# The three projections of a transformer layer in one stage, and four filter products per group of edges, on one core

## The chip, the cores and the metric

The kernel runs on 1 core of one Trainium2 chip. The metric is device time of one execution in microseconds (us); lower is better. A core has five engines that run programs of their own and meet through semaphores: TensorE (PE, its weight loads PEld), VectorE (DVE), ScalarE (ACT), GpSimd (POOL) and SyncE (SP), which issues most of the transfers.

## The reference

A graph network of two parts over 10,000 nodes with 512 features and 10,000 edges (src, dst), all in float32. Both parts work on `relu(layernorm(x))` and are added to x. What the change touches:

```python
# part L0, E = 10000 edges, F = 32, R = 20
ssp = lambda x: softplus(x) - LOG2
h   = ssp(f_ij @ W1 + b1)
Wij = (h @ W2 + b2) * rcut_ij[:, None]          # the filters, 4 of 6 groups of F are needed
...                                             # products of filters and gathered node rows,
agg = segment_sum(edge, idx_i, n)               # summed by node (idx_i = src)

# part L1, two layers, D = 512, H = 8 heads
for l in range(2):
    q = ((x @ Wq[l].T + bq[l]) * scaling).reshape(n, H, DH)
    k = (x @ Wk[l].T).reshape(n, H, DH)
    v = (x @ Wv[l].T).reshape(n, H, DH)
    scores = einsum('ehd,ehd->eh', q[dst], k[src])
    ...                                         # softmax over the edges of a target
    agg = segment_sum(w[:, :, None] * v[src], dst, n)
    attn = agg @ Wo[l].T + bo[l]
    x = batchnorm(x + attn)
    x = batchnorm(x + relu(x @ W1.T + b1) @ W2.T + b2)
```

## The kernel before, in words

**Shape of the work.** Nodes and edges are cut into 80 tiles (TILES) of 125 rows (PARTS); four tiles make a group, 20 groups. The node features stand transposed in SBUF as xT: 128 partitions, KC = 4 chunks of channels, 10,000 columns. A stage (`chip.stage()`) is one or more `nc.Block()`s; at the end of a stage all engines meet at a barrier.

**Projections (`project`, from L1382).** It is called three times a layer, each time as a stage of its own: queries (with bias), keys, values. A float32 product is made of three products of a fast type: both operands are split in a high part (a copy that rounds) and a low part (what is left). The first block loads the weights `w_raw` (128 x 4 x 512, 1 MB) in one transfer, ScalarE makes `w_high` of it (L1416), VectorE `w_low`. The second block runs over the tiles. ScalarE splits x (`x_high`, L1483) and evicts each PSUM bank into one of two buffers `row` (L1493), VectorE makes `x_low` (L1547), TensorE does 12 products of 125x128 by 128x512 a tile into one of four banks (L1592), SP stores each row tile to DRAM (L62, two DMAs: ROWS_DMA = 32). For queries and keys STEP is 2: one split has the columns of two tiles (250 x 4 = 1000 elements a partition); for values STEP is 1. In ScalarE's program a tile is evicted first, then x is split for a tile ahead, once the tile that used that buffer is done. A row buffer may be overwritten when its store has landed (`row_out`).

What runs beside it: in the queries GpSimd adds the bias row (L1539), and in the second layer VectorE normalises xT in place, four operations of 250 columns a step (L1552), two steps ahead of the split, and ScalarE's split waits for it. In the keys GpSimd gathers the queries of the edges' targets (`q_on_way`, three buffers, L1526) and SP stores them to `q_of_edge`. In the values (`scores_and_softmax`) SP loads those rows back, GpSimd gathers key rows by src (`k_rows<-k,src_i`, L1633), and VectorE multiplies both and reduces to the scores (`on_vector_tile`, L1652 on); in VectorE's program the split of tile t + 1 stands ahead of the score of tile t.

**Edges (`l0_edges`, L524 on).** For each of 20 groups TensorE does: `hidden_of(g + 2)` (W1), `filters(g + 1)`, `sums(g)`, then the work on positions (`count_group`: transposes, `look_up`, counts). For the filters ssp(h) is the sum of two parts: `hidden` = relu with a row of ones for the bias (33 rows), and `mag` (32 rows), the logarithm. `filters` (L654 on) does two products a tile into one bank psW, L661 with `hidden` and the next line with `mag`, each with the same weights w2, eight a group. `sums` (L671) adds the products of the edges by node with eight products. The look-up (L702) reads the ranks of earlier edges into one of two banks psG (psG<-xT in the rows); VectorE takes them (L918, the tile names are those of buffers that share the space of xT). GpSimd gathers node rows for the edges and scatters the sums to `agg_l` with indirect DMAs (L980). The position work is spread by two tables: beside groups 0 to 9 two groups each are counted (COUNTED), beside groups 10 to 19 two or three each are ranked (RANKED), with one look-up each.

**Start.** A setup block loads the weights of L0 (11 transfers on one semaphore) and computes the vector weights from them. Names used below from other stages: L2178 splits a 128 x 512 weight, L2317 is TensorE's product of the feed-forward part.

## Time and profile before

| | us |
|---|---|
| three timed runs | 3860.9 (median), 3861.99, 3853.57 |
| profiled execution, its own time | 3846.83 |
| its span | 3844.9 |
| TensorE busy | 2936.0 (76%), 12808 products |
| VectorE, ScalarE, GpSimd busy | 1974.7 (51%), 1547.5 (40%), 1660.8 (43%) |
| mean granted clock of TensorE | 0.853 of full |
| L1592, the projections' products, x5760 | 773.3 + 763.4 + 761.6 |
| idle of TensorE ahead of them | 157.8 |

Rows of the grouped view have: line, engine, operation, out<-in, count, busy time and mean of one, idle time before and what ended it. Rows of a timeline have: start in us from the start of the span, length in us, engine, line, operation, out<-in, partitions x elements; in brackets, how long the engine had stood before and what it waited for. xN is a run of N such instructions shown as one. "DVEq" is the engine's own sequencer (a wait instruction), "issue" a time in which it waited for nothing that is shown.

### The profile page before, as it was taken

The page shows a single profiled execution, that of the slowest core. Times are in us where ns is not written, and L with a number is a line of the kernel's source. Part 1 is how long each engine was busy: PE and PEld are TensorE (multiplying, and loading weights), DVE is VectorE, ACT ScalarE, POOL GpSimd, SP SyncE. Part 2 cuts the span into 40 slices and gives each one's busy share as a digit, 9 for nine tenths or more (in the row PEclk, how much of TensorE's full clock was granted, in tenths as well). Part 3 has the DMA queues.
Part 4 walks back from the last instruction along what each step waited for, and adds up shares of the span by engine and source line. Part 5 has one row for each costly group of instructions (what it writes and reads, how often), then busy time and mean ns, then how long its engine had stood idle before and what let it go on. Part 6 is the DMA issues. An engine that isn't in the chain of part 4 may idle for free. (4 is left out here: it accounts for less than half of the span.)

```text
span 3844.9 us, 56522 instructions
## 1 busy us (share of the span) xinstructions
PE 2936.0 (76%) x12808; PEld 2231.2 (58%) x12808; DVE 1974.7 (51%) x3858; ACT 1547.5 (40%) x2497; POOL 1660.8 (43%) x1341
## 2 busy tenths in 40 slices
PE   3648785677698997993996597989979939966843
PEld 2425564455576775662885455767756628854433
DVE  3635443555221123665664595642246656645988
ACT  3634353677333333331332522433333313335265
POOL 2327764111244224662884063432246628831611
PEclk8656566788799999996998798999989969988965
DMA  6845553676232566882444852336668824457567
GB/s 204 264 168 109 100 108 54 195 218 196 70 93 89 174 183 193 237 237 83 129 130 126 189 178 89 93 95 181 184 197 238 244 68 130 130 140 183 173 205 222
DMA packets 353652, 605.07 MB, mean 157 GB/s; under 512 B 168881, under 2 KB 180534, under 8 KB 336006
## 3 DMA queue, kind: packets, MB, share of 16 engines
q1 hardware_dynamic: 169368, 433.08, 37.7%
q0 software_dynamic: 183488, 165.52, 18.2%
q10 hardware_dynamic: 650, 5.00, 0.4%
q14 instruction: 112, 0.92, 0.1%
q8 instruction: 34, 0.56, 0.1%
HBM read 314.48 MB, written 303.18 MB: 161 GB/s over the span
## 5 line engine op out<-in xcount | busy, mean ns | idle before, releaser
L1592 PE MATMUL psP<-w_high,x_high 128*125 128x512 f32 x1920 | 773.3, 403 | 157.8 <-PEq L1588 155.7
L1592 PE MATMUL psP<-w_high,x_low 128*125 128x512 f32 x1920 | 763.4, 398 | 0.0
L1592 PE MATMUL psP<-w_low,x_high 128*125 128x512 f32 x1920 | 761.6, 397 | 0.0
L1547 DVE TENSOR_TENSOR x_low<-xT,x_high 128x1000 fp32r<-128x1000 f32 (+1 forms) x320 | 300.7, 941 | 782.8 <-DVEq L1545 782.8
L1493 ACT ACTIVATE row<-psP 125x512 f32<-125x512 f32 x480 | 287.4, 599 | 753.4 <-ACTq L1492 753.3
L1592 PEld LDWEIGHTS psP<-w_high,x_high 128*125 128x125 f32 x1920 | 358.9, 187 | 292.8 <-issue 207.1
L1592 PEld LDWEIGHTS psP<-w_high,x_low 128*125 128x125 f32 x1920 | 358.9, 187 | 92.7
L1592 PEld LDWEIGHTS psP<-w_low,x_high 128*125 128x125 f32 x1920 | 359.6, 187 | 85.8
L1539 POOL TENSOR_TENSOR row<-row,bias_row 125x512 f32<-125x512 f32 x160 | 208.5, 1303 | 297.0 <-POOLq L1538 297.0
L1483 ACT ACTIVATE x_high<-xT 128x1000 fp32r (+3 forms) x320 | 266.0, 833 | 159.9 <-ACTq L1478 133.3
L1633 POOL DMA_INDIRECT k_rows<-k,src_i x160 | 231.0, 1444 | 190.1 <-issue 130.9
L1801 POOL DMA_INDIRECT v_rows<-v,src_i x160 | 211.3, 1321 | 177.2 <-issue 161.7
L1933 PE MATMUL psY<-wo_high,a_high 128*125 128x512 f32 x640 | 267.4, 418 | 0.1
L1526 POOL DMA_INDIRECT q_on_way<-q,dst_ext x80 | 110.0, 1375 | 361.5 <-POOLq L1525 314.4
L1933 PE MATMUL psY<-wo_high,a_low 128*125 128x512 f32 x640 | 254.4, 397 | 0.0
L1933 PE MATMUL psY<-wo_low,a_high 128*125 128x512 f32 x640 | 253.3, 396 | 0.0
L1809 POOL DMA_INDIRECT agg<-y_rows,row_i x160 | 208.7, 1304 | 71.4 <-issue 45.8
L980 POOL DMA_INDIRECT agg_l<-summed,scat_i x80 | 164.8, 2060 | 122.3 <-issue 107.6
L1893 ACT ACTIVATE y_rows<-psY 125x512 f32<-125x512 f32 x160 | 95.9, 599 | 265.7 <-ACTq L1889 265.7
L1999 PE MATMUL psT_x<-ident,attn_rows 125*128 125x125 f32 x640 | 101.6, 328 | 114.6 <-PEq L1997 64.1
L1859 DVE TENSOR_TENSOR a_low<-psT_o,a_high 128x500 fp32r<-128x500 f32 x160 | 108.6, 679 | 155.8 <-DVEq L1858 155.8
L1999 PEld LDWEIGHTS psT_x<-ident,attn_rows 125*128 125x128 f32 x640 | 91.0, 173 | 126.4 <-issue 126.4
(310 smaller groups left out, 5418.3 us busy)
## 6 DMA issues: line engine op xcount, KB each, us to landing
q<-row SPq DMA_DIRECT2D x160, 224.0 KB
k<-row SPq DMA_DIRECT2D x160, 224.0 KB
v<-row SPq DMA_DIRECT2D x160, 224.0 KB
attn_rows<-agg SPq DMA_DIRECT2D x40, 896.0 KB
x_rows<-x_rows SPq DMA_DIRECT2D x80, 448.0 KB
agg_l<-xT SPq DMA_DIRECT2D x40, 448.0 KB
agg<-xT SPq DMA_DIRECT2D x20, 896.0 KB
xin_d<-in_x SPq DMA_DIRECT2D x40, 448.0 KB
```

Of the source, the lines that this page charges most:

```text
L980: nc.gpsimd.indirect_dma_start(out=T.agg_l0[j % 2][:, :], out_offset=bass.IndirectOffsetOnAxis(ap=T.scat_i[:, tile:tile + 1], axis=0), in_ ...
L1483: nc.scalar.activation(x_high[:, b], xs, ACT.Copy).then_inc(s["high_done"], 1)
L1493: nc.scalar.activation(row[:, b], psP[n][0:PARTS], ACT.Copy).then_inc(adone, 1)
L1526: nc.gpsimd.indirect_dma_start(out=q_rows[:, b], out_offset=None, in_=T.q[:, :], in_offset=bass.IndirectOffsetOnAxis(ap=T.dst_ext[:, 2 * u ...
L1539: nc.gpsimd.tensor_tensor(row[:, b], row[:, b], bias_row[:], ALU.add).then_inc(row_ready[b], 1)
L1547: nc.vector.tensor_tensor(x_low[:, b], xs, x_high[:, b], ALU.subtract).then_inc(s["split_ready"], 1)
L1592: last = nc.tensor.matmul(psP[k % 4][0:PARTS], x[:, b, c, j * PARTS:(j + 1) * PARTS], w[:, c], start=n == 0, stop=n == len(parts) - 1)
L1633: nc.gpsimd.indirect_dma_start(out=rows[:, b], out_offset=None, in_=table[:, :], in_offset=bass.IndirectOffsetOnAxis(ap=index, axis=0), bo ...
L1801: nc.gpsimd.indirect_dma_start(out=v[:, n], out_offset=None, in_=T.v[:, :], in_offset=bass.IndirectOffsetOnAxis(ap=T.src_i[:, t:t + 1], ax ...
L1809: nc.gpsimd.indirect_dma_start(out=T.agg[:, :], out_offset=bass.IndirectOffsetOnAxis(ap=T.row_i[:, t:t + 1], axis=0), in_=y[:, n], in_offs ...
L1933: last = nc.tensor.matmul(psY[b][0:PARTS], a[:, b, c], w[:, c], start=k == 0, stop=k == len(parts) - 1)
L1999: last = nc.tensor.transpose(psT[b][c][:, j * PARTS:(j + 1) * PARTS], rows[:, g % 4, j, c * 128:(c + 1) * 128], T.ident[0:PARTS, 0:PARTS])
```

## The change

One call of `project` a layer in place of three; all three phases run in one block, so there is no barrier between them.
- Weights: queries' and values' raw weights share the "even" room, keys' have the "odd" one; each has its own `w_low`. There is one `w_high`. Each load is four transfers with a semaphore each, and split in four pieces of 512 columns; TensorE waits for each piece in the first tile of a phase. The weights of queries and keys are loaded at the start of the layer, those of values once the queries are done. The raw space of the odd room later holds `k_rows`.
- x is split in single tiles in all phases. In ScalarE's program the split of tile t + 2 now stands ahead of the eviction of tile t. The last four tiles of a phase are written out: the weights of the next phase are split ahead of its first split of x and ahead of the eviction of the last tile.
- SP waits for the last two rows of a phase to land and then signals `q_in_dram` and `k_in_dram`, on which GpSimd's gathers of the queries and of the key rows wait; the loads of `q_rows` wait for `q_of_edge_in`. The last `store_q` now stands behind the landing of the last keys.
- Normalisation of the second layer: 125 columns a step, one step a tile.
- Edges: `mag` becomes rows 64 to 95 of `hidden`, w2 has the weights a second time in rows 64 to 95 and zeros between, so a tile takes one product of 96 rows in place of two; psW has two banks, psG one; `sums(g)` stands ahead of `filters(g + 1)`. The small loads of w2 and b2 move from the first wait of the setup to the second.

```diff
@@ l0_edges
-    mag = sb("mag", [F, 2, GROUP * PARTS])
-    hidden = sb("hidden", [F + 1, 2, GROUP * PARTS])
+    hidden = sb("hidden", [3 * F, 2, GROUP * PARTS])
-    psW = ps("psW", 1, [128, GROUP, 4 * F])[0]
+    psW = ps("psW", 2, [128, GROUP, 4 * F])
-    banks = ps("psG", 2, [128, 512])
+    looks, places = ps("psG", 1, [128, 512])[0], ps("psP", 1, [128, 512])[0]
...
-                    nc.tensor.matmul(psW[0:PARTS, j], hidden[:, g % 2, cols], W.w2[:, 0:4 * F], start=True, stop=False)
-                    last = nc.tensor.matmul(psW[0:PARTS, j], mag[:, g % 2, cols], W.w2[0:F, 0:4 * F], start=False, stop=True)
+                    last = nc.tensor.matmul(psW[g % 2][0:PARTS, j], hidden[:, g % 2, cols], W.w2[:, 0:4 * F], start=True, stop=True)
...
+                sums(g)
                 if g + 1 < GROUPS:
                     filters(g + 1)
-                sums(g)
...
-                small = mag[:, g % 2]
+                small = hidden[2 * F:3 * F, g % 2]
@@ project, SP
+            load_weight(0)
+            sp.dma_start(bias_row, bias.unsqueeze(0).to_broadcast([PARTS, D])).then_inc(s["bias_in"], 16)
+            load_weight(1)
...
+            for t in (TILES - 2, TILES - 1):
+                store(0, t, last_out)
+            last_landed()
+            for b in range(2):
+                sp.sem_inc(row_out[b], ROWS_DMA)
+            sp.sem_inc(s["q_in_dram"], 1)
+            sp.wait_ge(s["w_room_free"], 1)
+            sp.sem_inc(s["w_room_free"], -1)
+            load_weight(2)
+            for t in range(TILES):
+                store(1, t, row_out if t < TILES - 2 else last_out)
+                if t % 2 == 1 and t < TILES - 2:
+                    store_q(t // 2)
+            last_landed()
...
+            sp.sem_inc(s["k_in_dram"], 1)
+            store_q(TILES // 2 - 1)
+            sp.wait_ge(s["q_of_edge_in"], 1)
+            sp.sem_inc(s["q_of_edge_in"], -1)
+            load_q(sp, 0)
+            load_q(sp, 2)
@@ project, ScalarE
+            split(0, 0, 0)
+            split_weight(0)
+            split(0, 1, 1)
+            for phase in range(3):
+                with act.Fori(0, TILES // 4 - 1) as i:
+                    for n in range(4):
+                        read_by_pe()
+                        split(phase, i * 4 + n + 2, n % 2)
+                        evacuate(phase, n)
                 for n in range(4):
-                    evacuate(i * 4 + n, n)
-                    if n % STEP == STEP - 1:
-                        split(i * (4 // STEP) + n // STEP + 2, n // STEP % 2)
...
+                    read_by_pe()
+                    if n < 2:
+                        split(phase, TILES - 2 + n, n)
+                    elif phase < 2:
+                        if n == 3:
+                            if phase == 0:
+                                act.sem_inc(s["w_room_free"], 1)
+                            split_weight(phase + 1)
+                        split(phase + 1, n - 2, n - 2)
+                    evacuate(phase, n)
@@ project, GpSimd: bias of all 80 query tiles, then
+            pool.wait_ge(s["q_in_dram"], 1)
+            pool.sem_inc(s["q_in_dram"], -1)
...
+            pool.sem_inc(s["q_of_edge_in"], 1)
+            pool.wait_ge(s["k_in_dram"], 1)
+            pool.sem_inc(s["k_in_dram"], -1)
+            on_pool(pool)
@@ project, VectorE, phase of the values
+            split(0, 0)
+            split_weight(2)
+            for t in range(TILES):
+                if t + 1 < TILES:
+                    split(t + 1, (t + 1) % 2)
+                on_vector_tile(dve, t)
@@ project, TensorE
+                    for c in range(KC):
+                        if first and k == 0:
+                            pe.wait_ge(s["w_split"], 1)
+                            pe.sem_inc(s["w_split"], -1)
+                        for n, (x, w) in enumerate(((x_high, w_high), (x_high, w_low), (x_low, w_high))):
```

## Rows read from the trace of the kernel before

**Rows 1.** Table of windows: length, busy (count) of PE PEld DVE ACT POOL, clock, DMA, GB/s
```profile
988.40:1001.40 13.00, 0.03 (x1) 0.06 (x1) 3.67 (x3) 3.87 (x3) 0.00 (x0) 0.50 0.32 100
1001.40:1227.10 225.70, 225.70 (x960) 179.24 (x960) 46.57 (x39) 87.01 (x117) 102.16 (x79) 0.99 0.29 89
1227.10:1245.50 18.40, 0.04 (x2) 0.06 (x1) 3.67 (x3) 4.47 (x4) 2.90 (x3) 0.61 0.25 85
1245.50:1472.20 226.70, 226.65 (x960) 179.59 (x960) 46.57 (x39) 86.02 (x117) 53.59 (x39) 0.99 0.60 179
1472.20:1489.90 17.70, 0.00 (x1) 0.04 (x1) 3.12 (x3) 3.64 (x4) 0.98 (x1) 0.63 0.31 99
1489.90:1753.00 263.10, 239.76 (x960) 174.07 (x960) 157.40 (x239) 96.04 (x157) 169.03 (x120) 0.99 0.82 233
...
2826.00:3085.00 259.00, 236.94 (x960) 175.62 (x960) 156.96 (x239) 96.00 (x157) 167.90 (x120) 0.99 0.85 237
```

**Rows 2.** Timeline, from the queries to the keys of the first layer
```profile
1232.50 0.43 SPq L1406 DMA_DIRECT2D w_raw<-in_wk  x1
...
1237.84 1.91 ACT L1416 ACTIVATE w_high<-w_raw 128x2048 fp32r<-128x2048 f32 x1 [9.85 <-ACTq L1415]
...
1245.47 0.76 PE L1592 MATMUL psP<-w_high,x_high 128*125 128x512 f32 x1 [18.36 <-PEq L1588]
```

**Rows 3.** Timeline, one group of the second half of the edges stage
```profile
484.62 0.29 DVE L918 SCALAR_TENSOR_TENSOR xT<-psG,xT 125x125 f32<-125x125 f32 x1 [6.46 <-DVEq L914]
...
493.80 0.66 PE L661 MATMUL psW<-w,hidden 33*125 33x128 f32 x2 [3.50 <-PEq L658]
...
499.38 3.78 PE L671 MATMUL psR<-edge,xT 125*125 125x256 f32 x8
...
502.95 1.61 PE L702 MATMUL psG<-xT 80*125 80x125 f32 x8
...
504.71 0.29 DVE L918 SCALAR_TENSOR_TENSOR xT<-psG,xT 125x125 f32<-125x125 f32 x1 [6.48 <-DVEq L914]
```

**Rows 4.** Timeline, GpSimd's scatter of one group in the second half
```profile
525.97 2.00 POOL L980 DMA_INDIRECT agg_l<-summed,scat_i  x1 [2.60 <-issue]
```

**Rows 5.** Timeline, a weight split of 512 columns in another stage
```profile
2198.81 0.63 ACT L2178 ACTIVATE w_high<-w_raw 128x512 fp32r<-128x512 f32 x1 [7.10 <-ACTq L2177]
```

**Rows 6.** Timeline, two tiles of the values of the first layer
```profile
1502.45 0.40 SPq L62 DMA_DIRECT2D v<-row  x1
...
1504.85 0.60 ACT L1493 ACTIVATE row<-psP 125x512 f32<-125x512 f32 x1 [1.96 <-ACTq L1492]
...
1505.89 0.62 ACT L1483 ACTIVATE x_high<-xT 128x500 fp32r x1 [0.44 <-ACTq L1478]
...
1506.95 0.68 DVE L1547 TENSOR_TENSOR x_low<-xT,x_high 128x500 fp32r<-128x500 f32 x1 [0.35 <-DVEq L1545]
...
1507.78 0.47 PE L1592 MATMUL psP<-w_high,x_high 128*125 128x512 f32 x1 [0.88 <-PEq L1588]
...
1508.42 0.60 ACT L1493 ACTIVATE row<-psP 125x512 f32<-125x512 f32 x1 [1.91 <-ACTq L1492]
```

**Rows 7.** Timeline, normalisation in the queries of the second layer
```profile
2333.77 1.37 DVE L1552 TENSOR_SCALAR xT<-xT,bn_scale,bn_off 128x250 f32<-128x250 f32 x4 [0.44 <-PEq L1402]
...
2356.30 2.35 DVE L1552 TENSOR_SCALAR xT<-xT,bn_scale,bn_off  x4
2356.47 1.38 POOL L1539 TENSOR_TENSOR row<-row,bias_row 125x512 f32<-125x512 f32 x1 [1.45 <-POOLq L1538]
```

**Rows 8.** Timeline, TensorE's first product after two pauses in the feed-forward part
```profile
2309.86 0.76 PE L2317 MATMUL psY_f<-hid_parts,w_high 128*128 128x500 f32 x1 [3.02 <-PEq L2314]
...
3637.24 0.46 PE L2317 MATMUL psY_f<-hid_parts,w_high 128*128 128x500 f32 x1 [1.73 <-PEq L2314]
```

**Rows 9.** Timeline, first gather of key rows and the first score's product
```profile
1488.92 1.29 POOL L1633 DMA_INDIRECT k_rows<-k,src_i  x1 [22.42 <-issue]
...
1495.11 0.69 DVE L1652 TENSOR_TENSOR q_rows<-q_rows,k_rows 125x512 f32<-125x512 f32 x1 [4.77 <-DMA k_rows<-k,src_i]
```

More of the change, by code:

```diff
@@ L763, in softplus @@
                 finished(1)
-                nc.scalar.activation(small, small, ACT.Ln, bias=half[:, 0:1], scale=0.5).then_inc(s["hidden_ready"], 1)
+                nc.scalar.activation(small, small, ACT.Ln, bias=half[2 * F:3 * F, 0:1], scale=0.5).then_inc(s["hidden_ready"], 1)
             def evacuate(g):
@@ L1379, in _, with project, room @@
             do(ts(T.carry[:], psF[0:PARTS], key[:, 0:1], None, ALU.is_equal))
-def project(chip, sb, ps, T, xT, weight, bias, table, scores, normalise):
+def project(chip, sb, ps, T, xT, weights, bias, normalise):
     nc = chip.nc
-    w_high, w_low = sb("w_high", [128, KC, D], F32R), sb("w_low", [128, KC, D], F32R)
-    bias_row = None if bias is None else sb("bias_row", [PARTS, D])
+    w_high = sb("w_high", [128, KC, D], F32R)
+    def room(name):
+        with nc.sbuf_tensor(chip.unique(f"{name}_raw"), [128, KC, D], F32) as raw:
+            pass
+        return raw, sb(f"{name}_low", [128, KC, D], F32R)
+    rooms = [room("w_even"), room("w_odd")]
+    w_raws, w_lows = ([rooms[phase % 2][n] for phase in range(3)] for n in range(2))
+    q_rows = sb("q_rows", [PARTS, SLOTS, D])
+    k_rows = w_raws[1][0:PARTS]
+    bias_row = T.weight[:].rearrange("p h t -> p (h t)")[:, 0:D]
+    x_high, x_low = (sb(n, [128, 2, KC, PARTS], F32R) for n in ("x_high", "x_low"))
+    row = sb("row", [PARTS, 2, D])
@@ L1426, in project @@
-    STEP = 2 if scores is None else 1
-    x_high, x_low = (sb(n, [128, 2, KC, STEP * PARTS], F32R) for n in ("x_high", "x_low"))
-    row = sb("row", [PARTS, 2, D])
-    if scores is not None:
-        on_pool, on_vector_tile, on_vector_end, on_tensor_end, on_scalar_end, load_q = scores(chip, sb, ps, T)
+    w_in = [[chip.sem(f"w_in_{r}_{c}") for c in range(KC)] for r in range(2)]
+    row_ready, row_out, last_out = chip.sem2("row_ready"), chip.sem2("row_out"), chip.sem2("last_out")
+    q_came = [chip.counted(f"q_came_{b}", len(range(b, TILES // 2, SLOTS)) * 16) for b in range(SLOTS)]
@@ L1435, in _, with load_weight, store, last_landed @@
         def _(sp):
+            def load_weight(phase):
+                for c in range(KC):
+                    sp.dma_start(w_raws[phase][:, c], weights[phase][c * 128:(c + 1) * 128]).then_inc(w_in[phase % 2][c], 16)
+            def store(phase, t, out):
+                sp.wait_ge(row_ready[t % 2], 1)
+                sp.sem_inc(row_ready[t % 2], -1)
+                rows_dma(sp, tiles_of(tables[phase])[:, t], row[:, t % 2], out[t % 2])
+            def last_landed():
+                for b in range(2):
+                    sp.wait_ge(last_out[b], ROWS_DMA)
+                    sp.sem_inc(last_out[b], -ROWS_DMA)
@@ L1468, in _ @@
-            for b in range(2):
-                sp.wait_ge(row_out[b], ROWS_DMA)
-                sp.sem_inc(row_out[b], -ROWS_DMA)
+            with sp.Fori(0, TILES // 2 - 1) as i:
+                for b in range(2):
+                    sp.wait_ge(row_ready[b], 1)
+                    sp.sem_inc(row_ready[b], -1)
+                    rows_dma(sp, tiles_of(T.q)[:, ds(i * 2 + b, 1)].rearrange("p a d -> p (a d)"), row[:, b], row_out[b])
+            for t in (TILES - 2, TILES - 1):
+                store(0, t, last_out)
@@ L1496, in evacuate @@
                 act.sem_inc(s["psP_free"], 1)
[L1497 to L1510 removed]
+                act.sem_inc(s["to_bias"] if phase == 0 else row_ready[b], 1)
@@ new lines, in _ @@
+            pool.sem_inc(s["bias_in"], -16)
+            with pool.Fori(0, TILES // 2) as i:
+                for b in range(2):
+                    pool.wait_ge(s["to_bias"], 1)
+                    pool.sem_inc(s["to_bias"], -1)
+                    nc.gpsimd.tensor_tensor(row[:, b], row[:, b], bias_row, ALU.add).then_inc(row_ready[b], 1)
+            pool.wait_ge(s["q_in_dram"], 1)
+            pool.sem_inc(s["q_in_dram"], -1)
+            for u in range(TILES // 2):
+                b = u % SLOTS
+                if u >= SLOTS:
@@ L1530, in _ @@
                     pool.wait_ge(q_stored[b], ROWS_DMA)
                     pool.sem_inc(q_stored[b], -ROWS_DMA)
-            if scores is not None:
-                on_pool(pool)
-            if bias is not None:
-                with pool.Fori(0, TILES // 2) as i:
-                    for b in range(2):
-                        pool.wait_ge(chip.sem("to_bias"), 1)
-                        pool.sem_inc(chip.sem("to_bias"), -1)
-                        nc.gpsimd.tensor_tensor(row[:, b], row[:, b], bias_row[:], ALU.add).then_inc(row_ready[b], 1)
+                nc.gpsimd.indirect_dma_start(out=q_rows[:, b], out_offset=None, in_=T.q[:, :],
+                                             in_offset=bass.IndirectOffsetOnAxis(ap=T.dst_ext[:, 2 * u + 1:2 * u + 2], axis=0),
+                                             bounds_check=N - 1).then_inc(q_came[b][0], 16)
@@ L2626, in program @@
         for layer in range(LAYERS):
-            for weight, bias, table, scores in ((A.wq, A.bq, T.q, None), (A.wk, None, T.k, None),
-                                                (A.wv, None, T.v, scores_and_softmax)):
-                with chip.stage() as stage:
-                    project(chip, *allocator(stage), T, xT, weight[layer], None if bias is None else bias[layer], table, scores,
-                            normalise=layer > 0 and table is T.q)
+            with chip.stage() as stage:
+                project(chip, *allocator(stage), T, xT, [w[layer] for w in (A.wq, A.wk, A.wv)], A.bq[layer], normalise=layer > 0)
             with chip.stage() as stage:
```

246 lines of the change are left out of this document (99 added, 147 removed).

## The prediction

> **What bounds the kernel now.** I read the page first: one core, TensorE busy in three quarters of the span, in none of the other engines more than about half. A mean over stages says little, so I cut the six projections (queries, keys and values of two layers) out of the span in a table of windows [rows 1]. The first six rows are the first layer from its start to the end of its values. The query and key stretches (225.7 and 226.7 us) have TensorE busy all through: 80 tiles of 12 products, 2.8 us a tile, and nothing beside it can shorten them. Between stretches TensorE stands for 13.0, 18.4 and 17.7 us. The values stretch is 263.1 us (259.0 in the second layer) with the same 960 products: 3.29 us a tile, so about 37 us of TensorE's time is lost there, with the DMA engines 82 to 85% busy.
>
> One gap was then read in order of time [rows 2]: the weight load goes out at 1232.50, after the last query row has landed and the stage has closed, and TensorE begins at 1245.47. The gap is a barrier, a load of 1 MB, a split of 2048 columns on ScalarE and then on VectorE, another barrier and the first split of x. All of it is serial.
>
> In the edges stage I followed one group of the second half [rows 3]. VectorE waits 6.5 us for the looked-up counts (504.71), because TensorE, once the products are in (493.80), first does the eight filter products of the next group (to 499.38), then the sums (to 502.95), and only then the look-up. The groups are 20.1 us apart (484.62 to 504.71). GpSimd waits for the sums too: 2.6 us in one period [rows 4], so its own work takes about 17.5 us of the 20.1.
>
> **The change, part by part.** Sums are made against the profiled execution (span 3844.9, time 3846.8 us); the median of the three runs is 3860.9, 14.1 above it, and I add that at the end.
>
> *Start of a layer.* Now: 13.0 us from the issue of the weights to the first product [rows 1]. After: the first of four pieces (256 KB) lands, ScalarE splits it in 0.63 us (the same width in another stage [rows 5]), VectorE in some 0.68 (x_low of 500 columns [rows 6]), TensorE starts. The landing of a piece isn't in the trace; the whole load bounds it from above, 1232.50 to 1237.84 with hand-over = 5.3 us [rows 2], a quarter of it, 1.3, from below. I take 2.7, because a small transfer has a fixed part. With 0.7 of hand-overs: 4.7 us, a gain of 8.3. In the second layer the two first normalisations (1.37 us for four [rows 7]) stand behind the split of the weights today and will lie beside the load: gain 10. Together 18; bounds 12 and 22.
>
> *Queries to keys, twice.* w_high is one buffer, so ScalarE may overwrite it only when the last product of the queries is done. Then 0.25 (hand-over) + 0.63 + 0.68 + 0.4 = 2.0 us to the first product; the further pieces come about every 0.95 us against 0.69 that TensorE needs for three products, +0.7. Behind that the first eviction of the keys waits until the last two query rows have landed: ScalarE is late with the third split and TensorE stands again, about 1.5 us. So 18.4 becomes 4.2: 14.2 each, 28 together. The clock: after 3.02 us idle in another stage the first product took 0.76 us, the slow level; after 1.73 us it took 0.46 [rows 8]. The new gap lies between, so of the 2.8 us that a slow start costs (14 products 0.2 us apart more) I take half: 1.4 each. Together 31; bounds 20 and 36.
>
> *Keys to values, twice.* Only part of the gap goes. VectorE's third split stands in the program behind the score of tile 0, and that needs gathered key rows. The wait added on GpSimd (all queries of the edges stored, all keys in DRAM) has the whole row of gathers queued behind it, and SP's loads of the queries wait for the same. After the last key product: weights and splits to 4.4, eviction to 5, store issued to 6, landed by 8.8; the last store of gathered queries, now behind it on SP, landed by 12.4; first gather then; its rows are there 6.2 us later (1488.92 to 1495.11 [rows 9]), at 18.7; score and split 2.4; third tile at 21.4. Now the third tile starts 25.7 us after the last key product (17.7 of gap [rows 1] and two slow tiles). Gain 4.3 each, 9 together; bounds 2 and 20.
>
> *Pace of the values.* Today ScalarE evicts tile t and then splits x for tile t+2; the change turns this round. From the rows [rows 6]: eviction at 1504.85, split at 1505.89, VectorE's half at 1506.95 behind a score, TensorE at 1507.78 after 0.88 us of standing. That wait goes. But the eviction itself is late: the one at 1508.42 needs its row buffer, whose store was issued at 1502.45, 5.97 us before. With eviction and hand-over (1.2) this round is 7.2 us for two tiles, 3.6 a tile, and it isn't touched. The mean round, two times 3.29, is no shorter than what the stores take. So the gain is at least nothing, at most the distance to the pace of the keys (0.46 x 80 = 36 per layer). I take 8 and 6 us, near the lower end, because the store's round explains the present pace without the order of ScalarE's work.
> The row shows 5.97 us from the issue of a store to its buffer's next use at 82% DMA load. The Trainium skill (DMA: Bandwidth & Descriptors, "Latency and other measured facts") says that access to HBM takes 0.2 us on average and up to 2 us under high load; by that a faster ScalarE that loads the queues more would lengthen the round further, which speaks for the lower end.
>
> *Queries and keys in single tiles.* Splits of 500 columns in place of 1000: ScalarE 1.2 us a tile of 2.8, VectorE 0.68, both covered by TensorE. Chain from the last product of a tile to the split of the one after next: 0.25 + 0.62 + 0.15 + 0.68 + 0.25 = 2.0, against 2.8 of cover. Nothing; if the cover went it would be the second rival.
>
> *Edges.* The filters go from eight products to four (5.58 us [rows 3], 2.8 after), and behind the sums; the look-up then follows 2.8 us sooner. The sums themselves come 5.6 us sooner. One bank for the look-up (psG) costs nothing: the second look-up waits for transposed rows anyway. Ten groups by 2.8 us = 28 at most, but GpSimd's own 17.5 us a group stops it at 20.1 - 17.5 = 2.6, and in part it has a backlog: 21. The first sums of all are also up to 5.6 us sooner, and the first half runs at GpSimd's pace: 4. Together 25; bounds 8 (if scatters' landings set GpSimd's pace) and 34. Setup: two small loads later, +1.
>
> Sum: 18 + 31 + 9 + 14 + 25 - 1 = 96 us. 3846.8 - 96 = 3751 in a profile, 3765 as a median.
>
> **The rivals.**
> *The values run free.* If ScalarE's order is what holds the values back, their pace falls to 2.83: 71 us in place of 14, 3708. For it: TensorE stands at its split in each of these rows; against: the 5.97 us of the store.
> *Slower: single tiles hold up TensorE.* The values are the only stretch today with single-tile splits, and the only one that is slow (3.29 against 2.83 us a tile). If that form is the cause, queries and keys take it over: 0.46 x 320 tiles = +147, 3912, slower than before. It decides from 96 / 320 = 0.30 us a tile. Against it: the chain of 2.0 us, and in the values VectorE also has 1.4 us of scores a tile.
> *VectorE and GpSimd in the second layer's queries.* Four normalisations take 1.37 us alone, 2.35 where GpSimd's addition of the bias (1.38) runs beside [rows 7]: about 1 us of waiting, now once in two tiles. In single tiles it could come in each: 0.68 + 0.85 + 1.3 + hand-overs 0.4 = 3.2 us against 2.8, +0.4 x 80 = 32, 3797.
> The Trainium skill (SBUF — State Buffer, "SBUF: two separate sides") calls the port pair that the two engines share an exclusive lock, held for a whole instruction; the rows agree, and it is the rule that speaks against this part.
> *No gain in the edges.* GpSimd's scatters set the pace and give back what TensorE leaves: 3790.
> *The gaps don't close.* If the pieces come late or a drain of the queues stays, half of the 58 us at starts and gaps is lost: 3794.
>
> **How the numbers follow.** Forecast 3765, chance 0.60, own range 3738 to 3792. Values free 0.11; edges nothing 0.11; port lock 0.08; gaps 0.05; single tiles 0.05. The range 3706 to 3808 takes in all but the slow rival and the far ends of the bounds. A measurement of this kernel tells about 0.2% (8 us) from no change. Faster by more 0.93, within 0.02, slower 0.05.
>
> **What would show it.** Windows of the queries and keys of 222 to 227 us with TensorE busy throughout; a gap of 2 to 5 us before the keys, whose first product shows by 0.76 or 0.46 us which clock it had; two value tiles, then 10 to 14 us of standing before the third; a pace of 3.1 to 3.25 us in the values with evictions still waiting for rows; groups in the edges' second half 17.3 to 18 us apart, with VectorE's wait at 3.8 us. I am wrong if queries or keys exceed 2.9 us a tile, if the values fall below 3.0, or if the groups stay at 20.

## The result and the profile after

The changed kernel took 3797.75 us (median of four runs, 3792.96 to 3804.35), the kernel before beside it 3858.68: a ratio of 0.984 with an interval of 0.982 to 0.986, 61 us less. The forecast was 3765, the range 3706 to 3808. The profiled execution was the slowest of its four (3804.35, span 3802.5), that of the kernel before the fastest of its own, so the two profiles are only 42 us apart; the account below goes by stretches and by several runs.

The table of windows of the changed kernel, as in [rows 1]: start of the first layer, its queries, gap, keys, gap, values; then queries, keys and values of the second layer.

```profile
984.90:989.60 4.70, 0.01 (x1) 0.04 (x1) 1.53 (x3) 2.19 (x4) 0.00 (x0) 0.50 0.68 210
989.60:1214.90 225.30, 225.30 (x960) 178.63 (x960) 56.11 (x83) 89.15 (x161) 101.91 (x79) 0.99 0.32 95
1214.90:1216.80 1.90, 0.01 (x1) 0.03 (x1) 0.83 (x2) 1.61 (x4) 0.10 (x1) 1.00 0.43 129
1216.80:1446.00 229.20, 227.29 (x960) 179.94 (x960) 55.93 (x83) 92.57 (x162) 54.55 (x41) 0.99 0.61 182
1446.00:1447.80 1.80, 0.02 (x1) 0.05 (x1) 0.86 (x2) 1.63 (x4) 0.00 (x0) 1.00 0.19 65
1447.80:1716.30 268.50, 236.98 (x960) 177.15 (x960) 159.25 (x242) 96.57 (x161) 171.38 (x120) 0.97 0.80 230
2287.70:2539.50 251.80, 233.24 (x960) 174.90 (x960) 196.10 (x395) 89.44 (x161) 116.27 (x79) 0.99 0.28 85
2541.30:2771.10 229.80, 227.42 (x960) 179.65 (x960) 55.99 (x83) 92.80 (x162) 54.71 (x41) 0.99 0.61 182
2773.00:3037.80 264.80, 237.18 (x960) 176.34 (x960) 157.66 (x240) 96.10 (x160) 171.48 (x120) 0.97 0.82 233
```

The pauses between stretches are nearly gone: 4.7 us at the start where there were 13.0, and 1.9 and 1.8 where there were 18.4 and 17.7. The first layer's queries are as they were. The second layer's queries are not: from the start of the first product to the start of the last they took 251.4 us, where the kernel before took 225.65 (2338.72 to 2564.37). It is the one stretch that lost a lot, and VectorE is busy in it for 196.1 us.

The timeline shows what is left of the pause before the values: TensorE does two tiles and then stands for 11.56 us, because VectorE's third split (L1563, 1464.31) follows a score (L1687) that waited 12.32 us for gathered key rows.

```profile
1447.78 0.46 PE L1624 MATMUL psP<-w_high,x_high 128*125 128x512 f32 x1 [1.83 <-PEq L1622]
...
1455.77 1.29 POOL L1668 DMA_INDIRECT w_odd_raw<-k,src_i  x1 [23.68 <-POOLq L1555]
...
1462.35 0.69 DVE L1687 TENSOR_TENSOR q_rows<-q_rows,w_odd_raw 125x512 f32<-125x512 f32 x1 [12.32 <-DMA w_odd_raw<-k,src_i]
...
1464.31 0.68 DVE L1563 TENSOR_TENSOR x_low<-xT,x_high 128x500 fp32r<-128x500 f32 x1 [0.44 <-DVEq L1562]
...
1465.14 0.76 PE L1624 MATMUL psP<-w_high,x_high 128*125 128x512 f32 x1 [11.56 <-PEq L1618]
```

One correction to the section on the change: a room's raw weights and its `w_low` lie in the same bytes. `w_low` is written over the raw weights, so with `w_high` there are three spaces of this size in all.

### The profile page after: what moved, and what is told of

Read it like the earlier page. It is cut to its first block and busy times, and to the rows that moved or that the text cites. A ratio compares the mean times of both kernels' runs of the same rounds, so it can differ in the third digit from the quotient of the medians.

```text
span 3802.5 us, 57130 instructions
## 1 busy us (share of the span) xinstructions
PE 2870.3 (75%) x12648; PEld 2192.9 (58%) x12648; DVE 2057.8 (54%) x4197; ACT 1554.8 (41%) x2675; POOL 1672.5 (44%) x1342
## 5 line engine op out<-in xcount | busy, mean ns | idle before, releaser
L1563 DVE TENSOR_TENSOR x_low<-xT,x_high 128x500 fp32r<-128x500 f32 x480 | 349.6, 728 | 728.9 <-DVEq L1562 728.5
L1483 ACT ACTIVATE x_high<-xT 128x500 fp32r (+1 forms) x480 | 299.5, 624 | 667.6 <-ACTq L1493 480.3
L1624 PE MATMUL psP<-w_even_low,x_high 128*125 128x512 f32 x1280 | 508.5, 397 | 0.0
L1537 POOL TENSOR_TENSOR row<-row,weight 125x512 f32<-125x512 f32 x160 | 221.1, 1382 | 296.0 <-POOLq L1536 296.0
L1668 POOL DMA_INDIRECT w_odd_raw<-k,src_i x160 | 237.8, 1486 | 181.0 <-POOLq L1666 71.3
L1624 PEld LDWEIGHTS psP<-w_even_low,x_high 128*125 128x125 f32 x1280 | 240.5, 188 | 54.0
L1624 PE MATMUL psP<-w_odd_low,x_high 128*125 128x512 f32 x640 | 254.9, 398 | 0.0
L1546 POOL DMA_INDIRECT q_rows<-q,dst_ext x80 | 106.5, 1331 | 320.8 <-POOLq L1545 298.8
```

Of the source, the lines that this page charges most:

```text
L1483: nc.scalar.activation(x_high[:, b], xT[:, :, ds(t * PARTS, PARTS)], ACT.Copy).then_inc(s["high_done"], 1)
L1537: nc.gpsimd.tensor_tensor(row[:, b], row[:, b], bias_row, ALU.add).then_inc(row_ready[b], 1)
L1546: nc.gpsimd.indirect_dma_start(out=q_rows[:, b], out_offset=None, in_=T.q[:, :], in_offset=bass.IndirectOffsetOnAxis(ap=T.dst_ext[:, 2 * u ...
L1563: nc.vector.tensor_tensor(x_low[:, b], xT[:, :, ds(t * PARTS, PARTS)], x_high[:, b], ALU.subtract)\
L1624: last = nc.tensor.matmul(psP[k % 4][0:PARTS], x[:, b, c], w[:, c], start=c == 0 and n == 0, stop=c == KC - 1 and n == 2)
L1668: nc.gpsimd.indirect_dma_start(out=rows[:, b], out_offset=None, in_=table[:, :], in_offset=bass.IndirectOffsetOnAxis(ap=index, axis=0), bo ...
```

## The experiments

Each group of runs had the kernel before beside it on the same chip, and the ratios are to that; its median was 3858.7 us beside the changed kernel and 3866.8, 3866.9 and 3842.4 beside the three groups, so only ratios are compared between groups.

### The two halves of the change

The first run takes `project` of the changed kernel and `setup` and `l0_edges` of the one before, the second the other way round.

> The projections of the changed kernel with the edges and the setup of the kernel before. If the edges' part is worth the 9 us by which the last scatter came earlier (653.30 to 643.95), this runs at 3798 + 9 = 3807 us; if it is worth the forecast 25 us, which the profile would then hide, at 3823 us. In the second layer's queries the stretch must stay near 251 us in both cases.

> The edges and the setup of the changed kernel with the projections of the kernel before. Worth 9 us: 3859 - 9 = 3850 us; worth 25 us: 3834 us. If a later stage, bound by its transfers, gives back what the edges win (it gave back some 6 us between the last scatter and the first weight load in the profile), 3856 us or no difference.

Projections alone: 0.989 (0.986 to 0.992), 41 us less. Edges alone: 0.995 (0.994 to 0.997), 18 us less. Together 59 of the 61 measured, so the halves don't disturb each other. The edges are worth 18 us and not the 9 that the first pair of profiles showed. The issue of the last scatter bears it out: 653.30 and 660.1 us in the two traces with the old edges (before, projections alone), 634.6 to 644.0, mean 639.1, in eight with the new ones: 17.6 us apart. The first pair of profiles had the faster of the two traces with the old edges and the slowest of the eight with the new ones. At the first weight load of the projections the same traces are 14.6 us apart on average (993.7 and 979.2), so some 3 us may be given back on the way; two traces of the old edges are too few to tell.

### The second layer's queries: pairs, and no bias

```diff
@@ pairs: VectorE
-            def norm(t):
-                cols = ds(t * PARTS, PARTS)
+            def norm(u):
+                cols = ds(u * (2 * PARTS), 2 * PARTS)
...
-                    for b in range(2):
-                        split(i * 2 + b + 2, b)
-                        if first:
-                            norm(i * 2 + b + 4)
+                    split(i * 2 + 2, 0)
+                    if first:
+                        norm(i + 2)
+                    split(i * 2 + 3, 1)
@@ no_bias: GpSimd
-                    nc.gpsimd.tensor_tensor(row[:, b], row[:, b], bias_row, ALU.add).then_inc(row_ready[b], 1)
+                    cut = slice(0, 8) if normalise else slice(0, D)
+                    nc.gpsimd.tensor_tensor(row[:, b, cut], row[:, b, cut], bias_row[:, cut], ALU.add).then_inc(row_ready[b], 1)
```

> Changed kernel, but the normalisation goes in steps of two tiles as before (four operations of 250 columns, 1.37 us, for two tiles in place of 2 x 1.10). Theory one, VectorE and GpSimd take turns in the second layer's queries: the period was 3.14 us, the sum of both engines' work 0.68 + 1.10 + 1.30 = 3.08; now 2 x 0.68 + 1.37 + 2 x 1.30 = 5.33 us for two tiles against TensorE's 5.6, so the stretch falls from 251 to 226 to 231 us and the time by 20 to 25, to 3773 to 3778 us. Theory two, the chain in single tiles (split on ScalarE, then on VectorE behind a normalisation) is what is too long: VectorE's 1.37 us stands ahead of every second split as 1.10 did ahead of each, the stretch falls by 6 us at most, 3792 us or more.

> Changed kernel, but in the second layer GpSimd adds the bias to 8 of 512 columns only (that part of the computation is left out); all waits stay. Theory one, the two engines take turns: without GpSimd's 1.30 us a tile VectorE's 1.78 fit into 2.8, the stretch falls from 251 to 224 to 227 us, 3772 us. Theory two, the chain in single tiles: VectorE's normalisation still stands ahead of each split, the stretch stays above 240 us, 3787 us or more.

Without the bias: ratio 0.978 (0.975 to 0.981), some 27 us better than the changed kernel's 0.984, and the stretch was 226.3 us from its first product to its last (251.4 in the changed kernel by the same measure). GpSimd's additions, beside VectorE's normalisation, are the cause: the first layer's queries have the additions without the normalisation and took 225.3 us. In pairs: 0.983 (0.980 to 0.986), 4 us better than the changed kernel and within the intervals, and a stretch of 247.6 us. So theory one names the right engines, but the sum of their work doesn't decide: in pairs it was 5.33 us of 5.6, and the stretch hardly fell. VectorE's groups of lines of the changed kernel (2310 to 2510 us) and of the run without the bias (the same window) show the cost (columns: count | busy, mean ns | idle before):

```profile
L1576 DVE TENSOR_SCALAR xT<-xT,bn_scale,bn_off x259 | 101.7, 452 | 0.0
L1563 DVE TENSOR_TENSOR x_low<-xT,x_high 128x500 fp32r<-128x500 f32 x64 | 62.5, 977 | 40.8 <-DVEq L1562 40.8
```

```profile
L1577 DVE TENSOR_SCALAR xT<-xT,bn_scale,bn_off x288 | 79.6, 341 | 0.0
L1564 DVE TENSOR_TENSOR x_low<-xT,x_high 128x500 fp32r<-128x500 f32 x72 | 48.9, 679 | 78.6 <-DVEq L1563 78.6
```

A split takes 0.98 us beside GpSimd's additions and 0.68 without. The timeline of the run in pairs shows how:

```profile
2402.61 1.29 POOL L1537 TENSOR_TENSOR row<-row,weight 125x512 f32<-125x512 f32 x1 [1.52 <-POOLq L1536]
2402.62 2.38 DVE L1576 TENSOR_SCALAR xT<-xT,bn_scale,bn_off  x4
...
2409.39 1.29 POOL L1537 TENSOR_TENSOR row<-row,weight 125x512 f32<-125x512 f32 x1 [1.45 <-POOLq L1536]
2409.40 2.38 DVE L1576 TENSOR_SCALAR xT<-xT,bn_scale,bn_off  x4
...
2412.17 1.28 POOL L1537 TENSOR_TENSOR row<-row,weight 125x512 f32<-125x512 f32 x1 [1.49 <-POOLq L1536]
2412.24 1.75 DVE L1563 TENSOR_TENSOR x_low<-xT,x_high 128x500 fp32r<-128x500 f32 x1 [0.46 <-DVEq L1562]
...
2414.14 0.47 PE L1621 MATMUL psP<-w_high,x_high 128*125 128x512 f32 x1 [0.94 <-PEq L1615]
```

ScalarE's eviction ends about as VectorE's split ends, so GpSimd's addition (after the eviction) and VectorE's normalisation (after the split) start together, at 2409.39 and 2409.40. VectorE then takes 2.38 us in place of 1.37, the time of the same operations alone [rows 7]. The next split, for which ScalarE's half is done at 2411.3, is begun at 2412.24, meets the next addition, and takes 1.75 us in place of 0.68; TensorE stands for 0.94. The period is 12.36 us for four tiles (2401.78 to 2414.14), 3.09 a tile.

The Trainium skill (SBUF — State Buffer, "SBUF: two separate sides") has the two engines share a port pair that is an exclusive lock, held for a whole instruction: by GpSimd, or by VectorE in some of its operations. The rows agree but for a rest: 1.29 and 1.37 us one behind the other are 2.66, and 2.38 were measured.

### Half of the normalisation on ScalarE

ScalarE had 1.6 of 2.8 us free, and the run above tells what to take away: length on VectorE. Pairs as above, two chunks of four on each engine:

```diff
+            def norm_half(u):
+                cols = ds(u * (2 * PARTS), 2 * PARTS)
+                for m in range(KC // 2, KC):
+                    nc.scalar.activation(xT[:, m, cols], xT[:, m, cols], ACT.Identity, bias=T.bn_off[:, m:m + 1],
+                                         scale=T.bn_scale[:, m:m + 1]).then_inc(adone, 1)
...
                         split(phase, i * 4 + n + 2, n % 2)
                         evacuate(phase, n)
+                        if normalise and phase == 0 and n % 2 == 0:
+                            norm_half(i * 2 + n // 2 + 2)
@@ VectorE, norm
-                for m in range(KC):
+                for m in range(KC // 2):
```

> Changed kernel, but half of the second layer's normalisation (two of the four channel chunks) is done by ScalarE, and in steps of two tiles. The run without GpSimd's adds had a stretch of 226 us, the run in pairs 248: in it GpSimd's add began with VectorE's normalisation every time and made 1.37 us into 2.38, with the next split waiting behind. With half of it on ScalarE VectorE has 2 x 0.68 + 0.69 and GpSimd 2.6 us in two tiles, 4.65 of 5.6, and the longest wait behind a normalisation is 0.69 + 1.29 = 2.0 us: the stretch falls to 226 to 232 us, the time by 19 to 25. If not the length of VectorE's work but each single collision with GpSimd decides, the stretch stays above 240 us.

0.977 (0.975 to 0.979): 3778.55 us beside 3866.91. The stretch is 225.9 us. The collision is still there, but short enough to be covered, and ScalarE's own half runs beside both at its usual length:

```profile
2404.36 1.29 POOL L1551 TENSOR_TENSOR row<-row,weight 125x512 f32<-125x512 f32 x1 [1.37 <-POOLq L1550]
2404.37 1.75 DVE L1590 TENSOR_SCALAR xT<-xT,bn_scale,bn_off  x2
2404.38 1.08 ACT L1488 ACTIVATE xT<-xT,bn_off,bn_scale  x2 [0.38 <-ACTq L1509]
...
2406.72 0.68 DVE L1577 TENSOR_TENSOR x_low<-xT,x_high 128x500 fp32r<-128x500 f32 x1 [0.60 <-DVEq L1576]
```

This version beats both kernels: by the ratios some 28 us less than the changed one.

### What sets the pace of the values

Four runs. The first has three row buffers in the values; the third buffer lies in the fourth slot of the gathered key rows, which leaves three slots for those. The second has three slots and two row buffers. The third has ScalarE's old order in the values. The fourth writes only 21 of the 125 rows of each tile of v in the second layer and leaves out the rest. The second and the fourth were executed once each, so only their stretches are used here, not their times.

```diff
@@ third_row and slots3
-    k_rows = w_raws[1][0:PARTS]
+    k_rows = w_raws[1][0:PARTS, 0:3]
@@ third_row
+    row3 = [row[:, 0], row[:, 1], w_raws[1][0:PARTS, 3]]
@@ evict_first: ScalarE
                         read_by_pe()
+                        if phase == 2:
+                            evacuate(phase, n)
                         split(phase, i * 4 + n + 2, n % 2)
-                        evacuate(phase, n)
+                        if phase < 2:
+                            evacuate(phase, n)
@@ short_store: SP
+                if phase == 2 and normalise:
+                    for part in (slice(0, 8), slice(WIDE, PARTS)):
+                        sp.dma_start(tiles_of(T.v)[part, t], row[part, t % 2]).then_inc(out[t % 2], 16)
```

> Changed kernel, but the values have three row buffers in turn in place of two (the third takes the place of the fourth slot of gathered key rows, which then has three). Theory one, the values' pace is set by the round of a row buffer (eviction 0.60, hand-over, 5.6 us from the issue of its store to the next eviction into it, for two tiles 6.4 us, 3.2 a tile): three buffers give 2.1 a tile, so TensorE's 2.8 to 2.85 decides, the 78 tiles after the first wait take 222 us in place of 251, the time falls by 2 x 25 to 2 x 29 us. Theory two, the transfers themselves are the limit (DMA engines 82 to 85% busy), or GpSimd with 3.0 us a tile: the store takes longer as more are under way, the pace falls by 0.1 at most, 16 us in all; with one slot of key rows fewer it may even be slower.

> Changed kernel with two row buffers, but three slots of gathered key rows in place of four. It says what the run with three row buffers gave: there no eviction waited for a row, and the pace of the values was 3.44 us a tile in place of 3.22. If the slots set that pace (the round of a slot, about 10.4 us from one score to the one that uses it again, divided by three), this run has 3.4 to 3.5 too, values of 284 to 288 us. If each of the two takes its own part, it is slower still, 3.6 or more, and the third row buffer was worth the difference.

> Changed kernel, but in the values ScalarE evicts tile t before it splits x for tile t + 2, as in the kernel before. The forecast took 8 and 6 us for this order. Measured, the pace went from 3.29 to 3.22 us a tile in the first layer. If the order is the cause, this run is 5 to 12 us slower; if the single row buffer round sets the pace and the order is worth nothing, no difference within 4 us. In the rival that the values run free it would have been 50 us slower.

> Changed kernel, but in the second layer's values each store writes 21 of the 125 rows of a tile (83% of that layer's v are left out; the first layer is whole). Theory one, the round of a row buffer (a store of 5 to 6 us under way) sets the pace: the stretch of the second layer falls from 265 us to 240 or less (80 x 2.85 and the wait before the third tile). Theory two, the round of the key slots and GpSimd set it: 255 us or more, as VectorE's split stands behind scores that wait for rows. The transfers also have a sixth less to carry, so that the gathers may be faster as well; the waits of the evictions and of the scores tell which it was.

| from the first product of the values to the last, us | layer 1 | layer 2 |
|---|---|---|
| changed kernel | 268.1 | 264.5 |
| three row buffers, three slots | 284.5 | 288.3 |
| two row buffers, three slots | 284.1 | 287.8 |
| eviction first | 268.2 | 264.7 |
| short stores in layer 2 | 265.4 | 236.8 |

The run with three row buffers was slower than the changed kernel (0.996, 0.995 to 0.998), against its theory one. Its pair says why: with three slots the values take the same time, whether there are two row buffers or three. The slot taken away was what cost, and then the row buffer is worth nothing. (The run with three row buffers was 46 us slower than the changed kernel by the ratios; 40 us of it are in the two values, and 6 in the second layer's queries, which took 257.5 us from first product to last.) VectorE's product of a score (first fence: changed kernel, 1480 to 1700 us; second fence: three row buffers, the same window) shows the bound that moved:

```profile
L1687 DVE TENSOR_TENSOR q_rows<-q_rows,w_odd_raw 125x512 f32<-125x512 f32 x68 | 46.6, 686 | 1.1 <-DMA q_rows<-q,dst_ext 1.0
```

```profile
L1717 DVE TENSOR_TENSOR q_rows<-q_rows,w_odd_raw 125x512 f32<-125x512 f32 x64 | 44.2, 691 | 52.7 <-DMA q_rows<-q,dst_ext 39.4 <-DMA w_odd_raw<-k,src_i 13.1
```

With four slots a score hardly ever waits for rows (1.1 us in 68). There the stores set the pace, which short stores show. ScalarE's evictions and TensorE's first products, second layer, 2800 to 3030 us of the changed kernel, then 2790 to 2990 us of the run with short stores:

```profile
L1499 ACT ACTIVATE row<-psP 125x512 f32<-125x512 f32 x72 | 43.0, 597 | 99.7 <-ACTq L1498 99.6
L1624 PE MATMUL psP<-w_high,x_high 128*125 128x512 f32 x291 | 118.3, 407 | 17.2 <-PEq L1618 16.6
```

```profile
L1503 ACT ACTIVATE row<-psP 125x512 f32<-125x512 f32 x72 | 42.5, 590 | 9.2 <-ACTq L1502 8.6
L1628 PE MATMUL psP<-w_high,x_high 128*125 128x512 f32 x286 | 113.3, 396 | 0.0
```

The wait of an eviction for its row falls from 1.4 to 0.13 us, TensorE never stands after the third tile, and the stretch is 27.7 us shorter. The cover is thin on both sides: one slot fewer and the gathers are late, a store that lands sooner and nothing is. Short stores also take load off the DMA engines (0.69 busy in place of 0.84 after the third tile), so what of the 27.7 us is fewer bytes and what is the round of two buffers isn't told apart. Three row buffers with four slots would tell it; no run has them.

The order of ScalarE's work made no difference to the stretches (0.1 and 0.2 us). The time came out at 0.987 (0.985 to 0.989) against 0.984 (0.982 to 0.986), some 11 us, with intervals that overlap. In the two profiles the spans are 4.8 us apart, and more than that lies between the values of the first layer and the queries of the second, where both kernels have the same code: 577.8 us in place of 571.4. In the eight other traces with the new projections this part took 574.7 to 579.7 us, so the changed kernel's profile has it unusually short. The old order was no gain in any case.

### Splits ahead of the scores

```diff
@@ lag4: VectorE, values
+            scored = 0
+            for t in range(1, TILES):
+                split(t, t % 2)
+                behind = 4 - sum(t >= c for c in (24, 36, 48, 60))
+                while scored < t - behind:
+                    on_vector_tile(dve, scored)
+                    scored += 1
@@ SP
-                if t % 2 == 0 and t + SLOTS < TILES:
-                    load_q(sp, t + SLOTS)
+                if t % 2 == 0 and t >= 2 and t + 2 < TILES:
+                    load_q(sp, t + 2)
```

> Changed kernel, but in the values VectorE's program begins with the splits of four tiles more ahead of the first score, and catches up by one score at tiles 24, 36, 48 and 60; SP issues each load of query rows two tiles later. If TensorE's pause of 11.6 us before the third tile is VectorE's split standing behind a score whose key rows are not there, the pause goes below 1 us in both layers, and the time falls by 16 to 22 us. If the pace of the values is set elsewhere (row buffers, gathers), the last value comes earlier by less: what is won at the start is given back, 5 us or nothing.

It failed: 0.991 (0.989 to 0.993), 26 us slower than the changed kernel, and 20 us of it are in the two stretches of values. TensorE's pause shrank as foreseen, from 11.56 us before the third tile to 3.43 before the sixth (ScalarE's split was now behind an eviction that waited 5.57 us for its row). But the rest of the values went at (1717.99 + 0.40 - 1460.41) / 75 = 3.44 us a tile in place of (1715.87 + 0.40 - 1465.14) / 78 = 3.22. The product of a score waits for rows again (1480 to 1700 us):

```profile
L1693 DVE TENSOR_TENSOR q_rows<-q_rows,w_odd_raw 125x512 f32<-125x512 f32 x69 | 47.4, 687 | 30.5 <-DVEq L1690 14.4 <-DMA q_rows<-q,dst_ext 13.8 <-DMA w_odd_raw<-k,src_i 2.0
```

The edit had two parts, later scores and later loads of the query rows, and which of them did it stays open; the rows that came late were mostly those of queries (13.8 us of waiting, 2.0 for key rows), which speaks for the later loads. Here the slower pace cost more over 75 tiles than the pause at the start had.

### The parts of the edges

The first run only puts `sums(g)` ahead of `filters(g + 1)` in the kernel before. The second has all of the new edges but for that order.

> Kernel before, but in the edges the sums of group g stand ahead of the filters of group g + 1 (eight products as before, one bank psW, two banks psG). In eight runs with the edges of the changed kernel the last scatter was issued at 634.6 to 644.0 us (mean 639.1), in two with the old ones at 653.3 and 660.1: 17.6 us. Theory one, the look-up behind the filter products sets the groups' pace, as forecast: the order alone brings the look-up nothing (sums and eight products stand ahead of it either way), the last scatter stays at 650 to 660 us and the time within 0.2% of before. Theory two, GpSimd's wait for the sums sets it: the sums come 5.6 us sooner, the last scatter is at 636 to 645, the time 12 to 18 us shorter.

> Kernel before with the changed edges and setup (four products of 96 rows, two banks psW, one psG), but the filters of group g + 1 stand ahead of the sums of group g again. Theory one (look-up): all of the gain is there, last scatter at 636 to 645 us, time 12 to 18 us shorter than before. Theory two (sums for GpSimd): the sums come 2.8 us sooner, half of the gain or less, last scatter at 646 to 652 us.

Order alone: 0.997 (0.996 to 0.999), 10 us. All but the order: 0.996 (0.994 to 0.998), 16 us. The last scatter was issued at 637.8 and 636.9 us, beside 637.1 and 636.2 in two runs of the same group with all of the new edges. So each part alone brings the scatters nearly all of the gain, and neither theory holds by itself: the order alone helps, which the look-up can't explain, and four products alone help fully, where theory two had half. What both share is that the sums come sooner, by 5.6 or by 2.8 us, and 2.6 us was all that GpSimd waited in the row read before [rows 4]. That 2.8 us suffice fits this.

GpSimd's own rows bear it out in part. It stood this long ahead of the 40 scatters of the second half, and ahead of the first scatter of each of its ten groups, which needs the sums; every scatter also needs the landing of the one two tiles before:

| GpSimd's idle time in the second half, us | all 40 scatters | first of each group |
|---|---|---|
| old edges (before; projections alone) | 58.4; 60.3 | 28.3; 22.7 |
| order alone | 47.6 | 11.7 |
| all but the order | 47.8 | 19.1 |
| all of the new edges (ten traces) | 42.4 to 50.3 | 4.2 to 5.2 |

Each part alone takes 11 to 13 us out of this standing, and both together about as much. The profile doesn't name what ended these waits, so that the sums set the pace is likely and not shown; and the two traces of the old edges come from other groups of runs.

## Why the prediction was right and wrong

The sign and the wide range (3706 to 3808) held; the forecast's own range, 3738 to 3792, did not, and the time is 33 us over the forecast. The prediction named 2.9 us a tile in queries or keys as a sign of being wrong, and the second layer's queries passed it (3.14). By the steps:

- **Start of a layer.** Forecast 4.7 us to the first product; measured 4.7 (984.90 to 989.60) and 4.6 in the second layer. Gains 8.3 and 10.7 of 8.3 and 10 forecast.
- **Queries to keys.** Forecast a gap of 4.2 in all. Measured 1.9, with the rest inside the keys, which grew by 2.5 and 4.7 us: 14 us gained in the first layer and 12 in the second, of 15.6 each. Half of the slow start was to be saved, and in the first layer that came out: the first product took 0.46 us, but the fourth took 0.51 and the seven behind it 0.63, and the granted clock from 1217.50 to 1221.20 was 0.54, the level of 1.2 GHz, so the first tile took 4.42 us in place of 2.79, where the kernel before took 5.25 and 3.21 for its first two. In the second layer the kernel before lost only 1.5 us to its slow start, the changed one 1.6.

```profile
1216.81 0.46 PE L1624 MATMUL psP<-w_high,x_high 128*125 128x512 f32 x1 [1.90 <-PEq L1622]
...
1219.16 0.63 PE L1624 MATMUL psP<-w_odd_low,x_high 128*125 128x512 f32 x1
...
1221.23 0.40 PE L1624 MATMUL psP<-w_high,x_high 128*125 128x512 f32 x1
```

The term that was too small is the second standing, 1.5 us. It came ahead of the sixth tile and not of the third, as 1.85 and 2.34 us of standing, and the clock fell once more behind it (tiles of 4.41 and 4.30 us): 3.6 and 4.0 us in all. ScalarE's eviction at 1231.70 had stood 3.88 us for its row buffer. The four loads of the values' weights (1 MB) had been issued at 1222.89, just ahead of the first stores of keys; whether they are the cause was not tested.

- **Keys to values.** As forecast in kind: two tiles, then 11.56 us of standing (10 to 14 forecast). The third tile came 19.2 us after the last key product (21.4 forecast), a gain of 6.6 us in place of 4.3.
- **Pace of the values.** The 3.29 us a tile of the prediction count all 80 tiles with the slow start; from the third tile on the kernel before took 3.27 and 3.21 us, the changed one 3.22 and 3.17. That is 4 and 3 us of the 8 and 6 forecast, and even this is doubtful: the pace was 3.19 to 3.28 us in four traces with the old projections and 3.17 to 3.24 in five with the new values unchanged. The gain was forecast for ScalarE's order, and the order gave nothing (eviction first: no difference in the stretches). What the prediction set against a large gain, that stores bound the pace, held. Keys to values and pace together gave 10.5 and 10.0 us of 12.3 and 10.3.
- **Edges.** 18 of 25 us. By the start of the second half the eight traces with the new edges are 5.1 us ahead of the two with the old ones (467.6 and 472.8), 4 forecast; the term for the second half was mis-sized, 12.5 us at the last scatter in place of 21. It took 20.1 us a group from one period; over nine periods the scatters in the kernel before are (643.74 - 470.32) / 9 = 19.3 apart, in the changed kernel (632.54 - 468.34) / 9 = 18.2, and 17.3 to 18.2 in ten traces with the new edges (17.3 to 18 forecast). The end was right and the beginning too high: one period is no mean where groups vary. The path was wrong as well: VectorE's waits for the look-up fell about as forecast (5.5 to 7.1 us before, 2.9 to 5.7, mean 4.0, in the changed kernel, 3.8 forecast), but the order alone, which puts nothing less ahead of the look-up, brought the scatters nearly all of the gain.
- **Queries in single tiles: the step that failed.** It read "Nothing": the chain from product to split, 2.0 us, was covered by 2.8. That holds for the first layer's queries (225.3 us); the keys grew by 2.5 and 4.7 us, by the standing and the slow tiles at their start told above, and ran at 2.80 us a tile after it. In the second layer VectorE also normalises and GpSimd adds the bias. That was the rival of VectorE and GpSimd in the second layer's queries, with a chance of 0.08, 32 us and a time of 3797. Measured 25.7 us and 3797.75. Its working had 3.2 us a tile; the stretch gives 251.4 / 80 = 3.14. That the times agree so closely is luck: 6 us less were lost here, and other terms fell short by about as much.

The evidence for that rival was in [rows 7]: 1.37 us alone, 2.35 beside GpSimd. Its sum per tile, 3.2 against 2.8, spoke for it, and nothing was set against it but that the collision "could" come in each tile. A rival whose own sum passes the bound should have had most of the chance.

From the rows: 17.6 (edges) + 18.9 (starts) + 25.8 (queries to keys) + 20.6 (values) + 0.4 (first layer's queries) - 25.7 = 57.6 us of the 61 measured. Of what went against the forecast the second layer's queries are 26 us, the edges 7, queries to keys 5 and the values 2, 41 in all; some 8 us went the other way, 3.4 of them in no row.

## What to carry to other kernels

Before work is cut into smaller pieces, add up what two engines that take turns do in one period of the bound, and look at who starts together: here 0.68 + 1.10 + 1.30 us against 2.8 cost 26 us, as much as the closed gaps before the keys won in both layers, and a sum just below the bound (5.33 of 5.6) did not save it, as both engines started together. Here a stage had two rings of buffers, both with thin cover (two rows, four slots), and taking from one for the other only moved the wait; the wait of each ring's user (evictions 1.4 us, scores none) says which is short. And a term that comes from one period needs the mean of many, with the first and the last of them.

## What the runs showed of the hardware

VectorE's and GpSimd's elementwise operations ran nearly one after the other: 2.38 us together for 1.37 and 1.29 alone, and a split of 0.68 us took 1.75. ScalarE's operations on the same tensor were not slowed (1.08 us for two of 250 columns beside both). TensorE came out of pauses of 1.8 to 1.9 us at its fast level (first product 0.46 to 0.49 us) in all 40 cases of ten traces, but in 14 of them the clock fell to the slow level within 1.3 us after it and stayed there for 8 or 9 products of up to 0.63 us, though it had no further pause; in 26 it did not, and what decides between the two is not shown. Out of 11.56 us TensorE came at the slow level (0.76). The time of the kernel before differed by 25 us between groups of runs (3842.4 to 3866.9), so kernels of different groups are compared by ratio alone.
